# Packed rows, shared mask transfers and one score bank in the attention stage of a graph network kernel

## The diff under test

Row `c*512 + e*4 + k` of `run_d` and `frac_d` now holds edge `k*128 + e` of chunk `c`, so that each partition's four rows lie side by side in memory; the row indices, and the stores of each tile's first row, follow. Both masks of four chunks come in one transfer into one of two slots. The two matmuls of lines 794 and 795 are gone: the new difference is the score less the old maximum less the mask, in `PS[q]` alone, and weight and decay are exp(-relu(-d)) and exp(-relu(d)). The loops of all engines take eight chunks a turn instead of four.

```diff
-IT = NC // R
+T8 = 2 * R
+IT = NC // T8
...
-        identb = sb("identb", [P, P], bf16)
+        nidentb = sb("nidentb", [P, P], bf16)
...
-        sring = HT[:, 2 * CE:4 * CE].bitcast(bf16).rearrange("p (s e) -> p s e", s=R)
+        maskr = AH[:, :, :].rearrange("p b c -> p (b c)").bitcast(bf16)[:, 0:4 * R * CE].rearrange("p (s m c) -> p s m c", s=2, m=2)
...
                 def load(h, c):
-                    at = bass.ds(c * CE, CE)
-                    sp.dma_start(GZ[:, h, :, :], run_d[at, :].rearrange("(k e) f -> e k f", e=TILE)).then_inc(gld[h], 16)
-                    sp.dma_start(mring[:, h, :], cut_d[at].partition_broadcast(P)).then_inc(gld[h], 16)
-                    sp.dma_start(sring[:, h, :], seg_d[at].partition_broadcast(P)).then_inc(gld[h], 16)
+                    sp.dma_start(GZ[:, h, :, :], run_d[bass.ds(c * CE, CE), :].rearrange("(e k) f -> e k f", k=CT)).then_inc(gld[h], 16)
+                def load_masks(s, m):
+                    sp.dma_start(maskr[:, s, :, :], mask_d[:, bass.ds(m * (R * CE), R * CE)].partition_broadcast(P)).then_inc(mld[s], 16)
...
                 def store(q, c):
                     sp.wait_ge(ev, c + 1)
-                    sp.dma_start(frac_d[bass.ds(c * CE, CE), :].rearrange("(k e) f -> e k f", e=TILE), OSF[:, q, :, :]).then_inc(odma[q], 16)
+                    sp.dma_start(frac_d[bass.ds(c * CE, CE), :].rearrange("(e k) f -> e k f", k=CT), OSF[:, q, :, :]).then_inc(odma[q], 16)
+
+                load_masks(0, 0)
                 for h in range(R):
                     load(h, h)
-
...
+                        if not (last and n + R >= count):
                             sp.wait_ge(dif, c + 1)
-                            load(h, c + R)
-                        if not (first and h < 2):
-                            store(h % 2, c - 2)
-                body(0, True, False)
+                            load(n % R, c + R)
+                        if n % R == R - 1 and not last and not (count == T8 and n // R and last is None):
+                            load_masks(n // R, i * 2 + n // R + 2)
+                        if not (first and n < 2):
+                            store(n % 2, c - 2)
...
-            at_tiles = run_d[0:NC * CE, :].rearrange("(t e) f -> t (e f)", e=TILE)[:, 0:F]
+            at_tiles = run_d[0:NC * CE, :].rearrange("(c r) f -> c (r f)", r=CE)[:, 0:CT * F]
             nf = NC * CT // P
-            for b in range(nf):
-                sp.dma_start(at_tiles[b * P:(b + 1) * P, :], TF[:, b, :]).then_inc(zt, 16)
-            sp.dma_start(at_tiles[nf * P:NC * CT, :], TF[0:NC * CT - nf * P, nf, :]).then_inc(zt, 16)
-            sp.wait_ge(zt, 16 * (nf + 1))
+            for b in range(nf + 1):
+                n = min(P, NC * CT - b * P) // CT
+                for k in range(CT):
+                    sp.dma_start(at_tiles[b * (P // CT):b * (P // CT) + n, k * F:(k + 1) * F], TF[k:k + (n - 1) * CT + 1:CT, b, :]).then_inc(zt, 16)
+            sp.wait_ge(zt, 16 * CT * (nf + 1))
...
-                rows_of(AH[:, j, :], frac_d, last_i[:, j:j + 1], agg[j // 4])
+                rows_of(AH[:, j, :], frac_d, frac_i[:, j:j + 1], agg[j // 4])
...
                         pe.wait_ge(gfront, GF * c + 1)
                         if q == 0:
-                            pe.wait_ge(carried, i * (R // 2) + h // 2 + 1)
-                        if not (first and h < 2):
-                            pe.wait_ge(gback, GB * (c - 2) + GB)
-                        nc.tensor.matmul(PS[:, 4 + q, :], ident[:, :], RB[:, q * CE:(q + 1) * CE], start=True, stop=False)
-                        nc.tensor.matmul(PS[:, 4 + q, :], nident[:, :], RB[:, q * CE + 1:(q + 1) * CE + 1], start=False, stop=False)
-                        nc.tensor.matmul(PS[:, q, :], nident[:, :], RB[:, q * CE + 1:(q + 1) * CE + 1], start=False, stop=True, skip_group_check=True)
-                        nc.tensor.matmul(PS[:, 4 + q, :], identb[:, :], mring[:, h, :], start=False, stop=True).then_inc(dif, 1)
-                        if not (final and h == R - 1):
+                            pe.wait_ge(carried, i * R + n // 2 + 1)
+                        nc.tensor.matmul(PS[:, q, :], nident[:, :], RB[:, q * CE:(q + 1) * CE], start=False, stop=False, skip_group_check=True)
+                        nc.tensor.matmul(PS[:, q, :], nidentb[:, :], maskr[:, n // R, 0, h * CE:(h + 1) * CE], start=False, stop=True, skip_group_check=True).then_inc(dif, 1)
+                        if not (final and n == count - 1):
                             lift(1 - q, c + 1)
-                            values((h + 1) % R, c + 1, first and h < 1)
-                        if not (first and h < 2):
-                            turn_back(q, c - 2, first)
+                            values((h + 1) % R, c + 1, first and n < 1)
+                        if not (first and n < 2):
+                            turn_back(q, c - 2, first and n < 4)
...
                         act.wait_ge(dif, c + 1)
-                        nc.scalar.activation(PS[:, 4 + q, :], PS[:, 4 + q, :], ACT.Exp)
-                        if not (first and h < 2):
+                        if not (first and n < 2):
                             act.wait_ge(gback, GB * (c - 2) + GB)
-                        nc.scalar.activation(D01[:, q, CE:2 * CE], PS[:, q, :], ACT.Exp).then_inc(gx, 1)
-                        if first and h >= 2:
+                        nc.scalar.activation(D01[:, q, CE:2 * CE], PS[:, q, :], ACT.Relu, scale=-1.0)
+                        nc.scalar.activation(PS[:, 4 + q, :], PS[:, q, :], ACT.Relu).then_inc(gx, 1)
+                        act.wait_ge(gx, c + 1)
+                        nc.scalar.activation(D01[:, q, CE:2 * CE], D01[:, q, CE:2 * CE], ACT.Exp, scale=-1.0)
+                        nc.scalar.activation(PS[:, 4 + q, :], PS[:, 4 + q, :], ACT.Exp, scale=-1.0).then_inc(gp, 1)
...
-            step(v.tensor_copy(identb[:, :], ident[:, :]))
+            step(v.tensor_copy(nidentb[:, :], nident[:, :]))
...
-                dve.wait_ge(lasts, 1)
+                step(v.tensor_copy(last_i[:, r_], trow[:, r_]))
+                def rows(edges):
+                    hi, mid, lo = (row_i[:, k, r_] for k in range(3))
+                    step(v.tensor_scalar(hi, edges, 9, 9, ALU.logical_shift_right, ALU.logical_shift_left))
+                    step(v.tensor_scalar(mid, edges, 7, 3, ALU.logical_shift_right, ALU.bitwise_and))
+                    step(v.tensor_scalar(lo, edges, TILE - 1, 2, ALU.bitwise_and, ALU.logical_shift_left))
+                    step(v.tensor_tensor(hi, hi, mid, ALU.add))
+                    step(v.tensor_tensor(hi, hi, lo, ALU.add))
+                    return hi
+                dve.sem_inc(lasts, 1)
+                step(v.tensor_copy(frac_i[:, r_], rows(last_i[:, r_])))
+                step(v.tensor_copy(head_i[:, r_], cum[:, r_]))
+                step(v.tensor_copy(cum[:, r_], rows(head_i[:, r_])))
...
-                def heads(i, h, c):
-                    dve.wait_ge(gld[h], 48 * i + 48)
+                def heads(i, n, c):
+                    h, s = n % R, n // R
+                    dve.wait_ge(mld[s], 16 * i + 16)
+                    dve.wait_ge(gld[h], 32 * i + 16 * s + 16)
                     v.tensor_tensor(HM[:, h % 2, :].rearrange("p (k e) -> p k e", e=TILE),
-                                    sring[:, h, :].rearrange("p (k e) -> p k e", e=TILE),
+                                    maskr[:, s, 1, h * CE:(h + 1) * CE].rearrange("p (k e) -> p k e", e=TILE),
...
-                    dve.wait_ge(gx, c + 1)
+                    dve.wait_ge(gp, c + 1)
```

More of the change, by code:

```diff
@@ L68, in dram @@
             return nc.dram_tensor(name, shape, dt).ap()
-        cut_d = dram("cut_d", (TR * TILE,), bf16)
+        mask_d = dram("mask_d", (2, TR * TILE), bf16)
         wsum_d = dram("wsum_d", (TR * TILE, 1))
@@ L76, in build @@
         tab_d = dram("tab_d", (NBR * P, F))
-        seg_d = dram("seg_d", (TR * TILE,), bf16)
         run_d = dram("run_d", (NC * CE + NB * P, F))
@@ L131, in build @@
         last_i = sb("last_i", [P, NB], i32)
+        frac_i = sb("frac_i", [P, NB], i32)
+        row_i = sb("row_i", [P, 3, NB], i32)
         deg = sb("deg", [P, NB])
@@ L276, in build @@
         odma = [sem(f"odma{q}") for q in range(2)]
-        mld = [sem(f"mld{h}") for h in range(R)]
+        mld = [sem(f"mld{h}") for h in range(2)]
         ga = sem("ga")
@@ L281, in build @@
         gx = sem("gx")
+        gp = sem("gp")
         gfront = sem("gfront")
@@ L361, in _ @@
             sp.wait_ge(cutd, 1)
-            sp.dma_start(cut_d.rearrange("(b p e) -> p b e", p=P, e=TILE), cut_t).then_inc(maskst, 16)
+            sp.dma_start(mask_d[0, :].rearrange("(b p e) -> p b e", p=P, e=TILE), cut_t).then_inc(maskst, 16)
             sp.wait_ge(segm, 1)
-            sp.dma_start(seg_d.rearrange("(b p e) -> p b e", p=P, e=TILE), seg_t).then_inc(segst, 16)
```

(86 more changed lines are left out.)

## What the kernel has to compute

```python
h = jnp.maximum(_layernorm(x, axis=-1), 0.0)
f_src = feat @ W_src.T + b_src      # f_dst, f_v in the same way, 3125 x 128
a = f_src[src] + f_dst[dst]         # 100000 x 128
e = jnp.where(a >= 0, a, 0.2 * a)
seg_max = jax.ops.segment_max(e, dst, num_segments=n)
ex = jnp.exp(e - seg_max[dst])
seg_sum = jax.ops.segment_sum(ex, dst, num_segments=n)
rst = jax.ops.segment_sum(f_v[src] * ex / seg_sum[dst], dst, num_segments=n)
x = x + rst
```

## Baseline

| What | Value |
|---|---|
| median of 3 runs | 4158.74 us (4157.04 to 4169.53) |
| the profiled execution's own time, and its span | 4163.28 us, 4161.4 us |
| TensorE, VectorE, ScalarE, GpSimd busy, share of the span | 70%, 51%, 19%, 38% |
| mean granted TensorE clock over the span | 0.782 |
| instructions of line 797, one for each chunk | the first starts at 2577.3 us, the last at 3836.6 us |
| hardware DMA queue q1 | 388154 packets, 611.92 MB, 42.2% of 16 engines |
| software DMA queue q0 (the indirect transfers) | 65680 packets, 109.05 MB, 10.5% |

### One profiled run, no edit

How to read it: one execution, slowest core, us unless ns; L and a number is a source line. 1 busy time by engine, 2 the same in 40 slices (tenths; PEclk the granted TensorE clock), 3 DMA queues, 4 the chain that set the end, 5 groups by cost and what they waited for, 6 DMA issues and landing times.

```text
span 4161.4 us, 49598 instructions
## 1 busy us (share of the span) xinstructions
PE 2902.6 (70%) x14451; PEld 1743.6 (42%) x14451; DVE 2105.0 (51%) x4819; ACT 781.5 (19%) x1986; POOL 1588.5 (38%) x1665
## 2 busy tenths in 40 slices
PE   1444534444444566879777763999999999999188
PEld 1333323333333122434332222666666666666044
DVE  4656566556556222331310022777777777776520
ACT  0101111101101000100010011444444444444100
POOL 1666436666666000030000005555656556563200
PEclk6555555555555899879899956999999999999597
DMA  9940093000000999013179704888888888886142
GB/s 392 375 165 1 5 383 135 1 1 1 1 1 1 348 407 368 0 54 105 64 261 330 271 25 132 238 245 244 245 247 249 238 240 249 242 250 193 52 145 72
DMA packets 460279, 725.77 MB, mean 174 GB/s; under 512 B 64483, under 2 KB 334862, under 8 KB 460206
## 3 DMA queue, kind: packets, MB, share of 16 engines
q1 hardware_dynamic: 388154, 611.92, 42.2%
q0 software_dynamic: 65680, 109.05, 10.5%
q10 hardware_dynamic: 6372, 3.91, 0.3%
HBM read 443.75 MB, written 280.94 MB: 174 GB/s over the span
## 4 chain that ended last, share of the span: by engine, by line
PE 47%; issue 21%; DMA 11%; DVE 9%; another core or an unknown queue 5%; SPq 2%; ACTq 2%; POOL 1%; ACT 1%; DVEq 0%; POOLq 0%
DMA G<-adj_d 11%; PE PS L559 7%; PE PS L738 5%; PE PS L767 4%; PE PS L762 4%; PE PS L794 4%; PE PS L796 4%; PE PS L795 4%; SPq L368 2%; PE PS L761 2%; DVE G L1225 2%; PE PS L746 2%; DVE G L1224 1%; PE PS L829 1%
## 5 line engine op out<-in xcount | busy, mean ns | idle before, releaser
L511 POOL DMA_INDIRECT adj_d<-D,place x782 | 749.6, 959 | 610.0 <-DVE place L1236 404.6
L498 POOL DMA_INDIRECT G<-tab_sv,src_e x784 | 746.2, 952 | 519.2 <-issue 434.2
L605 PE MATMUL PS<-wst,G 128*128 128x4 bf16 x1564 | 104.3, 171 | 616.4 <-DVE G L1225 592.2
L595 PE MATMUL PS<-ident,kst 128*128 128x128 f32 x1564 | 465.7, 453 | 88.3 <-ACT wst L1030 59.3
L1224 DVE SCALAR_TENSOR_TENSOR G<-PS,kst,tri 128x128 bf16<-128x128 f32 x782 | 270.8, 346 | 365.0 <-remote 295.3
L595 PEld LDWEIGHTS PS<-ident,kst 128*128 128x128 f32 x1564 | 362.0, 321 | 94.3 <-ACT wst L1030 59.7
L605 PEld LDWEIGHTS PS<-wst,G 128*128 128x128 bf16 x1564 | 72.4, 107 | 728.9 <-DVE G L1225 675.3
L1225 DVE TENSOR_SCALAR G<-PS,kst 128x256 bf16<-128x256 f32 x782 | 371.4, 475 | 0.0
L1440 DVE TENSOR_TENSOR_SCAN RB<-mring,RB,PS 128x512 f32<-128x512 bf16 x196 | 251.1, 1281 | 137.1 <-issue 105.0
L1029 ACT ACTIVATE kst<-G 128x2 f32 (+1 forms) x391 | 79.4, 203 | 1067.7 <-DVE place L1236 899.0
L528 POOL DMA_INDIRECT run_d<-V,head_i x25 | 24.0, 959 | 665.1 <-ACT V L1108 657.7
(11 more groups left out here) (324 smaller groups left out, 4773.3 us busy)
## 6 DMA issues: line engine op xcount, KB each, us to landing
G<-adj_d SPq DMA_DIRECT2D x350, 512.0 KB, 5.7
frac_d<-OSF SPq DMA_DIRECT2D x196, 512.0 KB
adj_d<-RB SPq DMA_DIRECT2D x7, 12800.0 KB, 54.6
run_d<-RB SPq DMA_DIRECT2D x4, 12992.0 KB
VT<-run_d SPq DMA_DIRECT2D x196, 256.0 KB
mring<-cut_d SPq DMA_DIRECT2D x196, 128.0 KB
HTx<-seg_d SPq DMA_DIRECT2D x196, 128.0 KB
OSF<-cnt_d SPq DMA_DIRECT2D x42, 512.0 KB
```

The costliest lines, as they stand in the source:

```text
L498: pool.indirect_dma_start(dest, None, table, bass.IndirectOffsetOnAxis(ap=idx, axis=0)).then_inc(done, 16)
L511: pool.indirect_dma_start(adj_d, bass.IndirectOffsetOnAxis(ap=place[:, w, k:k + 1], axis=0), pay[:, w, k, :], None).then_inc(sgr[g % 2], 16)
L595: last = nc.tensor.matmul(PS[:, r % 2, k * P:(k + 1) * P], kst[:, r, k:k + 1].to_broadcast([P, P]), ident[:, :], start=True, stop=True)
```

## Expected

GpSimd was to become the limit with DMA near it, at about 5.2 us a chunk: 1.09 us less over 196 chunks saves 214 us, stores and index arithmetic add 13, so 4159 - 214 + 13 = 3958 us, range 3910 to 4040.

## Timing with the edit

Change in run time: +3.8%.

The changed kernel takes 4323.94 us (median of 9 runs, 4285.92 to 4336.19) against 4162.72 us for the kernel before (10 runs beside it): a ratio of 1.0375, 95% interval 1.0345 to 1.0406. The forecast was 3958 us. The profiled execution took 4284.88 us, so the traces show 122 us of the difference between spans (4283.1 less 4161.4 us), not all of it.

A forecast was written before the change was run, and what follows sets the result against it.

The forecast's parts named there:

- TensorE set the pace and would be freed of 1.72 us a chunk: Attention stage: TensorE takes 6.29 us a chunk; without lines 794 and 795 it would need 4.57 us.
- GpSimd would be the next limit, at about 5.05 us a chunk: Attention stage: four gathers at 1.24 us with a wait between chunks make GpSimd the limit; about 5.2 us a chunk.
- the DMA engines, at 5.2 us a chunk before, might bind near 5.6 us: Attention stage: longer pieces should lower DMA's 5.2 us, amount unknown; at 5.6 us a chunk, about 4035 us in all.
- ScalarE's two more passes stay hidden: Attention stage: ScalarE's 2.7 us a chunk gains two passes and a wait, about 0.6 us each, staying well under 5 us.
- 28 small stores cost 10 us and the index arithmetic 3: Ahead of the stage: 21 more stores at 0.47 us each add 10 us; VectorE's index operations perhaps 3 us.
- the time could rise, to about 4370 us, if gaps let TensorE's clock fall: Attention stage: clock falling from 0.99 to 0.62 makes 7.3 us a chunk; slower by over 0.3% given 0.03.

## Looking back

### Why the prediction was wrong

**The main cause.** The two matmuls that the change removes had kept GpSimd waiting. With them TensorE took 6.29 us a chunk, GpSimd was through with its four gathers in 4.7 us and then stood still for about 1.6 us. Without them GpSimd often goes straight on to the next chunk's gathers, and during such runs, mostly of eight, the signals of TensorE's matmuls arrive 3.7 us late in the median (the signal of the last matmul of the difference). Everything that waits for TensorE stands still, then TensorE itself. The changed kernel has 74 late signals in 143 recorded chunks (9 in 186 before) and a mean chunk of 6.97 us. Two runs show the cause from both sides. With a pause of about 1 us in GpSimd's stream after each four gathers, and nothing else altered, the changed kernel falls from 1.0375 to 0.9807 of the time before, and these late signals to 11 of 183. With a fifth gather that fills GpSimd's pause, the kernel before rises from 4215 to 4618 us (one run).

**That TensorE set the pace and would be freed of 1.72 us a chunk: right, but the base was too short.** The forecast took the undisturbed chunk of 6.29 us for all; with nine chunks longer than 8 us the mean before was 6.46 us. Undisturbed chunks of the changed kernel run from one difference to the next in 4.58 us, against the 4.57 us forecast. With 1.72 us of filler put back in their place, the changed kernel takes 0.9972 of the time before.

**That GpSimd would be the next limit, at about 5.05 us a chunk: the cost of a gather right, what such a stream does to the others wrong.** A gather still takes 1.25 us from start to start. The step that failed is the one from "GpSimd needs about 5.05 us" to "so a chunk takes about 5.2 us". It treated a full gather stream as a floor that leaves the other engines' signals alone. The runs showed instead that such a stream costs: 6.97 us a chunk, 1.77 us more than forecast, which over 195 chunks is 345 us. The 63 chunks longer than 8 us account for all of it: they lie 374 us above 5.2 us a chunk between them, and the other 132 take 4.98 us in the mean. The warning stood in the trace before: chunks of 8 to 12 us, seven times, each after a run of seven gathers.

**That the DMA engines, at 5.2 us a chunk before, might bind near 5.6 us: they did not.** The longer pieces were said to lower the 5.2 us by an unknown amount. With the two matmuls' work put back as filler, which keeps the pace at 6.46 us, the share of a stretch of 200 us is 0.73 at 242 GB/s, where it had been 0.83 at 244 GB/s. With three gathers a chunk and the fourth tile loaded plainly, the same bytes went at 285 GB/s. So packing eases the DMA engines, but the time has not fallen by it; whether it would be needed at a faster pace isn't shown, as no run went without it there.

**That ScalarE's two more passes stay hidden: right.** They are in the kernel with the filler, which is no slower than the one before, and in the undisturbed chunks of 4.58 us.

**That 28 small stores cost 10 us and the index arithmetic 3: about right.** From GpSimd's first gather of the stage to the first difference it is 10.4 us longer than before (39.5 against 29.1 us), and the index operations that VectorE has in addition take 2.8 us (1807.0 to 1809.8). The first difference starts 20.9 us later (2598.2 against 2577.3 us), but the other 10.5 us arose earlier, in code that isn't changed.

**That the time could rise, to about 4370 us, if gaps let TensorE's clock fall: the side came true, not the mechanism.** That the measured 4324 us is near is luck. The clock did fall, to 0.83 to 0.91 in the middle of the stage and not to 0.62, but not for want of work: with the pause in GpSimd's stream, TensorE is busy for the same 157.6 of 200 us and is granted 0.98, against 0.88 without. It falls in the long stalls: after one of 5.00 us the next matmuls, which add the leaky slope, take 2.08 in place of 1.02 us, the level of 1.2 GHz, and so make the stall longer. In the trace the stage has 352 us at that level, against 20 us before and 34 us with the pause. The Trainium skill (TensorE: Matmul & The Clock Gate, What's actually happening) calls the slow level the default and says that activity releases it; by that rule stalls bring it on, and the trace agrees, as 5 us of standing still are followed by matmuls at half speed.

**What stays open.** Why a run of gathers holds back TensorE's signals isn't shown. It doesn't hold back all signals: those of VectorE's running maximum (125 recorded in the changed kernel) came 12 ns after its end or sooner. The Trainium skill (DMA: Bandwidth & Descriptors, SWDGE vs HWDGE vs iDMA) says that GpSimd itself computes and writes the descriptors of such transfers; no run here ties that to TensorE's signals. Nor is it known whether the matmuls end at their recorded times and only their signals wait, since their ends are modelled. And the rule isn't strict: of the 74 late signals, 59 came once GpSimd had stopped and the others while it went on; with three gathers a chunk 15 of 37 late signals came at runs of only three, if a pause of 0.6 us ends a run; and with the pause after each four gathers an earlier signal of each chunk, that of its score, is still 1.6 us late in 125 of 182 recorded chunks (4.6 us in 85 of 171 without the pause). That signal is due about 0.4 us after the start of the fourth gather; in the kernel before, the signal of the difference was due 0.5 us after it and punctual in 169 chunks. So the pause bounds the lateness; what sets it off isn't known.

### What to carry to other kernels

Before work is taken off the engine that sets the pace, look at what the freed time will let the others do without a pause, not only at what they can do at most: here GpSimd's gathers beside TensorE's signals. A stall that the trace of the tuned kernel shows only every 168 us, marked "remote" and following a run of gathers, is worth a look, since a change may make it the rule. And when an engine seems to disturb the others, giving it a short pause is a cheap test: 1.2 us of useless work a chunk turned 3.75% slower into 1.9% faster. It is well to count every signal of the engine before and after: here one kind nearly recovered and another stayed late by less.

### What was not expected of the hardware

- Two signals of TensorE whose matmuls are recorded about 1 us apart arrived 0.05 us apart and about 5 us late, during a run of eight indirect gathers of 1.25 us each. In the kernel before, all 9 late signals in 186 came after GpSimd had stopped, 1.5 us after its last gather in the median; signals of VectorE's running maximum came at most 12 ns after its end.
- GpSimd's iota operations between the gathers did no such harm, although they made it busier (160.62 of 200 us against 112.64): a signal held back during the fourth gather arrived while they ran, about 1.1 us after that gather's end.
- With the packed rows and one of four indirect transfers made a plain one, the chunks of 5.43 us took the DMA engines to 285 GB/s, where the kernel before had 244.
